# Two products of a layer pipeline moved to other PSUM banks

## The edit

The result of "up" goes to bank 4 (was 5), the turned rows "x3t" of the router to bank 0 (was 4). The lists of waits follow: "up" now waits for "ev" of its own group, and the waits for "Xs" of one group back and "o1" of two groups back go to "ffn0"; "x3t" waits for "x1s" of four groups on and for "eT" and "marked"; "lturn" and "s23" wait for "upm" where they waited for "ev"; "s01" takes the wait for "x3T" from "s23"; "ont" waits for "eT" of its own group. Operations, operands and the planned order are the same.

```diff
--- before.py
+++ after.py
@@ -1026,27 +1026,27 @@
 
         FIRST = {"oT": -10, "x1": 50, "x1s": 52, "x1r": 54, "cn": 60, "xn": 62, "recip": 64}
         BANKS = {"cturn": (3,), "cT": (3,), "y": (0,), "x1": (0,), "cnturn": (3,), "knT": (3,), "k": (1,),
-            "k1": (1,), "v": (2,), "v1": (2,), "xturn": (3,), "xT": (3,), "pk": (4,), "ev": (4,), "up": (5,),
-            "upm": (5,), "h01": (0, 3), "g01": (0, 3), "h23": (1, 2), "g23": (1, 2), "ffn0": (1, 5),
+            "k1": (1,), "v": (2,), "v1": (2,), "xturn": (3,), "xT": (3,), "pk": (4,), "ev": (4,), "up": (4,),
+            "upm": (4,), "h01": (0, 3), "g01": (0, 3), "h23": (1, 2), "g23": (1, 2), "ffn0": (1, 5),
             "ffn1": (1, 5), "lturn": (4,), "lowT": (4,), "xmt": (3,), "qnT": (3,), "q": (3,), "q1": (3,),
             "s01": (0, 3), "cl01": (0, 3), "s23": (2, 4), "cl23": (2, 4), "et01": (0, 2), "eT01": (0, 2),
             "et23": (3, 4), "eT23": (3, 4), "o": (1, 5), "o1": (1, 5), "ont": (4,), "onT": (4,), "gate": (4,),
-            "gl": (4,), "x3t": (4,), "x3T": (4,), "lgt": (0,), "rt": (0,), "rank": (2,), "pos": (2,)}
+            "gl": (4,), "x3t": (0,), "x3T": (0,), "lgt": (0,), "rt": (0,), "rank": (2,), "pos": (2,)}
 
         FREE = {"y": (("x1s", 1, 1), ("g", 2, 2), ("eT", 3, 2),), "cnturn": (("xT", 1, 1), ("eT", 3, 4),),
             "k": (("k1", 1, 1), ("Xs", 2, 1), ("o1", 3, 1),), "cturn": (("knT", 0, 1), ("g", 1, 2),),
             "xturn": (("cT", 0, 1),), "pk": (("lowT", 1, 1), ("eT", 2, 4),),
-            "v": (("g", 1, 4), ("eT", 2, 2), ("pos", 4, 1),), "up": (("Xs", 1, 1), ("o1", 2, 1),),
+            "v": (("g", 1, 4), ("eT", 2, 2), ("pos", 4, 1),), "up": (("ev", 0, 1),),
             "h01": (("knT", -1, 1), ("x1s", -1, 1), ("cl", 1, 2),),
             "h23": (("k1", -1, 1), ("v1", 0, 1), ("cl", 1, 4), ("o1", 2, 1),),
-            "ffn0": (("upm", 0, 1), ("g", 0, 4),), "lturn": (("ev", 0, 1), ("cl", 1, 4), ("gl", 2, 1),),
+            "ffn0": (("Xs", 1, 1), ("o1", 2, 1), ("g", 0, 4),), "lturn": (("upm", 0, 1), ("cl", 1, 4), ("gl", 2, 1),),
             "xmt": (("knT", -2, 1), ("eT", 1, 4),), "q": (("qnT", 0, 1),),
-            "s01": (("x1s", -2, 1), ("q1", 0, 1), ("eT", 1, 2),),
-            "s23": (("ev", -1, 1), ("v1", -1, 1), ("x3T", 2, 1), ("pos", 3, 1),),
+            "s01": (("x1s", -2, 1), ("q1", 0, 1), ("eT", 1, 2), ("x3T", 2, 1),),
+            "s23": (("upm", -1, 1), ("v1", -1, 1), ("pos", 3, 1),),
             "et01": (("g", -1, 2), ("g", -1, 4), ("cl", 0, 4), ("marked", 2, 1),),
             "et23": (("xT", -2, 1), ("g", -1, 2), ("lowT", -1, 1), ("cl", 0, 2), ("gl", 1, 1),),
-            "o": (("Xs", -1, 1), ("o1", 1, 1),), "ont": (("cl", -1, 4), ("x3T", 1, 1),), "gate": (("onT", 0, 1),),
-            "x3t": (("ev", -3, 1), ("eT", -1, 4), ("gl", 0, 1),),
+            "o": (("Xs", -1, 1), ("o1", 1, 1),), "ont": (("cl", -1, 4), ("eT", 0, 4),), "gate": (("onT", 0, 1),),
+            "x3t": (("x1s", -4, 1), ("eT", -1, 2), ("marked", 1, 1),),
             "lgt": (("g", -3, 2), ("cl", -2, 2), ("eT", -1, 2), ("marked", 1, 1),),
             "rank": (("eT", -2, 2), ("pos", 1, 1),)}
         PARTS_OF = {"g": 4, "cl": 4, "eT": 4}
```

## The computation

```python
def _L0_ffn_ref(x, W1, b1, W2, b2, scale):
    lt = x[:, 1:17, :]                      # 16 tokens of each sequence
    even, odd = lt[:, ::2, :], lt[:, 1::2, :]
    m1 = (even[:, :4, :, None] * odd[:, :4, None, :]).reshape(Bx, Hx, Dx)
    m2 = (even[:, 4:, :, None] * odd[:, 4:, None, :]).reshape(Bx, Dx, Hx)
    h = x @ W1.T + scale * einsum('bsd,bhd->bsh', x, m1) + b1   # second order in x: "up"
    h = gelu(h)
    return h @ W2.T + scale * einsum('bsh,boh->bso', h, m2) + b2

def _L1_ffn_ref(x, Wr, br, W1, b1, W2, b2):
    logits = x.reshape(T, D) @ Wr + br      # router, on turned rows of x: "x3t", "x3T", "lgt"
    topk_logits, topk_idx = top_k(logits, 2)
    gates = softmax(topk_logits)
    ...                                     # two of 8 experts for each token

x = x + tanh(g_xattn[0]) * _L0_xattn_ref(_layernorm(x), ctx, ...)
x = x + tanh(g_ffn[0]) * _L0_ffn_ref(_layernorm(x), ...)
x = x + tanh(g_xattn[1]) * _L1_xattn_ref(_layernorm(x), ctx, ...)
x = x + tanh(g_ffn[1]) * _L1_ffn_ref(_layernorm(x), ...)
```

## Where the time went without the edit

| what | before |
|---|---|
| median of 3 runs | 1023.73 us (1021.66 to 1026.86) |
| profiled execution, its own time | 1029.08 us |
| its span in the profile | 1027.3 us |
| TensorE matmul busy | 829.4 us (81%) |
| VectorE busy | 667.0 us (65%) |
| ScalarE busy | 440.3 us (43%) |
| GpSimd busy | 350.3 us (34%) |
| mean granted TensorE clock | 0.895 of full speed |
| 640 to 680 us: TensorE, VectorE, ScalarE busy | 36.23, 36.98, 21.60 of 40 us |

### One profiled run, no edit

One profiled execution on the slowest core, in us unless ns is written; L12 is line 12 of the kernel. 1 busy time (PEld: TensorE's weight loads), 2 busy tenths in 40 slices (PEclk: granted clock), 3 DMA queues, 4 the chain that ended last, 5 costly groups with the idle time before them and its releaser, 6 DMA issues. The chain is left out here.

```text
span 1027.3 us, 32778 instructions
## 1 busy us (share of the span) xinstructions
PE 829.4 (81%) x12147; PEld 675.9 (66%) x12147; DVE 667.0 (65%) x1981; ACT 440.3 (43%) x735; POOL 350.3 (34%) x471
## 2 busy tenths in 40 slices
PE   4677699898989989719889989887888777687891
PEld 2445587786868778616567567566588676677781
DVE  6984477675767667655686899989475754324423
ACT  3463254353535445513435446535353544234440
POOL 4554000000000000012121144554245688756671
PEclk9898799998999989858998899899798899789996
DMA  8466654353544435149999980000222245347664
GB/s 233 125 192 170 163 143 131 108 142 101 144 125 117 137 101 142 55 150 130 143 147 189 142 101 17 19 17 16 71 75 79 85 130 141 108 130 222 173 176 126
DMA packets 125889, 126.27 MB, mean 123 GB/s; under 512 B 15885, under 2 KB 99986, under 8 KB 125616
## 3 DMA queue, kind: packets, MB, share of 16 engines
q1 hardware_dynamic: 121200, 115.80, 50.0%
q0 software_dynamic: 4544, 8.44, 2.4%
HBM read 75.27 MB, written 49.81 MB: 122 GB/s over the span
## 5 line engine op out<-in xcount | busy, mean ns | idle before, releaser
L797 ACT ACTIVATE probs<-psum 128x1024 f32<-128x1024 f32 x64 | 129.2, 2018 | 92.1 <-PE psum L886 92.1
L1372 ACT ACTIVATE hE<-psum,w 128x128 f32<-128x128 f32 x312 | 89.2, 369 | 156.2 <-PE psum L1855 156.2
L861 PE MATMUL psum<-q_stack,window 128*128 128x16 bf16 x4096 | 132.1, 192 | 0.0
L861 PEld LDWEIGHTS psum<-q_stack,window 128*128 128x128 bf16 x4096 | 126.4, 100 | 0.0
L1839 PE MATMUL psum<-sums,hE 128*128 128x128 f32 x624 | 95.3, 300 | 26.5 <-DVE xe L1657 22.6
L1263 POOL DMA_INDIRECT y_rows<-y,y_at x78 | 80.3, 1030 | 90.2 <-DVE y L1647 74.2
L851 PEld LDWEIGHTS psum<-q_content,k_stack 128*128 128x128 bf16 x2048 | 82.5, 101 | 37.5 <-DMA k_stack<-k_scratch 8.6
L1839 PEld LDWEIGHTS psum<-sums,hE 128*128 128x128 f32 x624 | 83.8, 208 | 33.4 <-ACT hE L1372 16.2
L778 POOL COPY v_now<-V_all 128x128 f32 (+1 forms) x64 | 18.9, 296 | 245.0 <-PE psum L877 245.0
L1855 PE MATMUL psum<-xe,w 128*128 128x128 f32 x624 | 92.9, 297 | 10.0 <-POOL w L1273 5.7
L851 PE MATMUL psum<-q_content,k_stack 128*128 128x32 bf16 x2048 | 86.5, 198 | 9.9 <-DMA k_stack<-k_scratch 8.1
(11 more groups left out here) (246 smaller groups left out, 1608.4 us busy)
## 6 DMA issues: line engine op xcount, KB each, us to landing
sums<-w2e SPq DMA_DIRECT2D x78, 256.0 KB
x_rows<-RT SPq DMA_DIRECT2D x2, 8256.0 KB, 72.9
os_scratch<-o_sum SPq DMA_DIRECT2D x64, 128.0 KB, 3.1
q_scratch<-q_part SPq DMA_DIRECT2D x48, 128.0 KB, 2.3
k_scratch<-k_part SPq DMA_DIRECT2D x24, 256.0 KB, 2.9
q_stack<-q_scratch SPq DMA_DIRECT2D x64, 96.0 KB
q_content<-q_scratch SPq DMA_DIRECT2D x64, 96.0 KB
k_stack<-k_scratch SPq DMA_DIRECT2D x64, 96.0 KB
```

The lines of the kernel that those rows point to most:

```text
L797: act.activation(probs[(k + 1) % 2][:, :].rearrange("p (n i) -> p i n", n=BLK), S_ps[(k + 1) % 3].rearrange("p a (i n) -> p (a i) n", n=BL ...
L861: mm = pe.matmul(sv[:, i // 32, i % 32, :], wnd[:, SEQ - 1 - i:SEQ - 1 - i + KEYS], qi[:, i, :], start=False, stop=False, skip_group_check ...
L1372: ins = act.activation(hE[j % 2][:, c, :], hidden(b, j)[:, c * P:(c + 1) * P], ACT.Relu, bias=b1[:, c:c + 1])
```

## Measured

Change in run time: +1.2%.

| measurement | changed, median | before, median | ratio, 95% interval |
|---|---|---|---|
| the one that was forecast, 4 runs each | 1034.08 us (1028.33 to 1042.63) | 1022.69 us (1017.46 to 1026.86) | 1.0123 [1.007, 1.0176] |
| once more, 10 runs | 1033.78 us (1029.37 to 1042.39) | 1025.55 us (33 runs) | 1.0087 [1.005, 1.0123] |
| a third time, on another chip, 10 runs | 1024.74 us (1019.5 to 1035.79) | 1024.04 us (23 runs) | 1.0031 [0.999, 1.0073] |

The forecast was 1020.8 us, with a range from 1016 to 1025.5. The medians are of all executions; the ratios and the averages further down leave out those more than 1.5% above the fastest of the same kernel (1041.1 and 1037.94 us of the 33 of before, 1034.42 us of the 23, 1035.79 us of the last row), and with all of them in, the means of the second row are 1035.2 and 1026.5 us.

A forecast was written before the change was run, and what follows sets the result against it. The prediction took TensorE, in fixed order and nearly always busy, to bound the layer stage. Gains of 2.4 us over five groups plus 0.5 us for the clock gave 1020.8 us, range 1016 to 1025.5.

The forecast's parts named there:

- The wait ahead of "up" goes: TensorE, layer stage: the bank wait for "o1", 9.4 us in five waits, is removed; "up" starts some 2.36 us earlier.
- The idle time moves behind "up": TensorE: the router's turn must wait for statistics x1s, ending at 608.25 us, so most of the 2.36 us is given back.
- The rest of the group gains 0.4 to 0.5 us and hands it on to the next: Turn, "k" and scores come earlier; VectorE passes it on: four groups at 0.45 us, one at 0.6, 2.4 us in all.
- The clock adds or takes some: TensorE behind the gap: turn and "k" may find full clock, some 0.3 us more per group, or half; counted 0.5 us.
- The way to the other side: Gap behind "up" grows to 2.6 us, turn and "k" at half clock, five groups lose about 0.8 us each: 1028 us.

## Review

### Why the prediction was wrong

The main cause of the measured outcome: with the bank wait gone, the second-order product "up" runs some 2.5 us earlier against the work around it (it starts 3.49 us ahead of the last step of the statistics, 0.95 us before), and TensorE's idle time lies behind it, ahead of the turn of the router's rows. That "up" runs early is what costs: with its old wait given back in the new banks the kernel took 1026.82 us, ratio to before 1.0018, where the changed kernel stood at 1033.78 us and 1.0087 on the same chip. And it costs through the idle time behind it: with eight products without use per group put into it, the changed kernel took 1022.14 us (0.9971 of before), and the kernel before, its own idle time filled alike, 1020.03 us (0.9978 of before on another chip), so the two layouts come out alike.

How idle time of about the same length (10.8 us in the four groups in place of 9.4) costs more there is shown only in part. TensorE's half clock has a share: in the changed kernel's slowest profiled execution four groups took 12.2 us more than before, 9.4 us of it longer matmul time at a lower granted clock, and the changed kernel's executions differ with their time at half clock (correlation 0.89). But on average it had 228 us at half clock against 218, and 10 us more at half clock lose at most 5 us (an estimate: "up" took 2.05 us at half clock and 1.02 us at full clock), half of the 9.5 us by which the means differ. The rest has no measured cause.

- The wait ahead of "up" goes, and "up" starts right behind the product before it: right. 9.4 us of waits became 0.4 us.
- The idle time moves behind "up", to the turn of the router's rows, which waits for the statistics: right. 10.8 us of waits in four groups, up to 2.9 us each.
- The rest of the group gains 0.4 to 0.5 us and hands it on to the next, 2.4 us in sum: right only up to the hidden layer, which in the group read closely (the fifth of eight) started 0.40 us earlier against the statistics. Nothing of it was handed on: this group took 37.67 us where it had taken 37.11, and four groups took 152.8 us in the execution with short stretches at half clock, 152.0 before.
- The clock adds or takes some, counted as 0.5 us of gain in all: this is the step that failed, in sign and in size. The prediction asked only whether the turn and k behind the gap would find the full clock. They did (the key projection k took 1.02 us). It did not ask where the half clock would lie instead. It lay 5.9 us behind the gap's end, on the first products of the hidden layer: 3.50 us in place of 1.96 in the same group, a loss of 1.54 us on the path to gelu, against a gain of 0.40; VectorE had other work and the group lost 0.56 us. In that group before, half clock fell on "up", whose end nothing waited for. In two of the four groups before it fell on the hidden layer as well, so over the four groups this move cost 0.8 us and cannot be the whole loss.
- The same step missed that the half clock can last. In the slowest profiled execution it lasted 10.2 us from 617.0 us on and the group took 40.6 us, the one before it 43.2 us; groups of the changed kernel with a short stretch took 37.6 to 37.8 us. Nothing in the sum had a term of this size.
- The way to the other side that was named (the gap grows to 2.6 us, the turn and k run wholly at half clock, 1028 us) had the gap nearly right (2.9 us) and named the clock, but on the wrong products, and was priced below the 1034.08 us measured.
- The banks themselves cost nothing that can be seen: with the router's rows alone in the new bank the ratio was 0.9996 [0.9961, 1.0031].
- The range of 1016 to 1025.5 us was built on a sum of a few tenths of a microsecond per group. Single executions of the kernel before span 1017 to 1041 us and those of the changed one 1019 to 1043; the three executions of before that were at hand, 1021.66 to 1026.86 us, did not show that.

The Trainium skill, page "TensorE: Matmul & The Clock Gate", section "HAM oscillation — how this bites in real kernels", describes a kernel in which a wait for DMA in every iteration sends the array back to its half clock, again and again, and the next products start slow. The traces agree that the fall repeats with each group, and in the kernel before the product right behind the gap of 2.36 us did run slow (2.05 us). In the changed kernel it was otherwise: the products right behind the 2.9 us gap ran at full speed, and those 5.9 us later did not.

What stays open: the idle time is not the only thing that brings the half clock. With the gap of the kernel before filled down to 0.58 us the hidden layer still took 3.55 us, and with the gap of the changed kernel filled it took 3.60 us in one group. It follows the scores, products of 32 rows and 64 columns; whether they bring it was not tried. Nor do single profiles show why some executions get the long stretches: one came with the changed kernel's gap filled, too (40.7 us). The filling did not save its time in the four groups of the profiles: they add up to 154.3 and 153.0 us in the two filled kernels, no less than the 152.0 us of before. What follows them was shorter, 305.6 and 302.8 us, against 308.2 to 314.1 us in the profiles of before, of the changed kernel and of the one with its wait given back; why is not known. The loss itself is 0.3 to 1.2% by the measurement taken. The runs that take it apart were made on the chip where it was 0.9%; on another chip it was not clear of zero (1.0031 [0.999, 1.0073]), and the old wait was not given back there.

### What to carry to other kernels

Removing a wait ahead of a product that nobody is waiting for can just move the idle time; before counting a gain, follow the engine's order to the next wait, and look at what the gap and the half clock will lie on then. Half clock on a product with slack is cheap; on the chain that sets the period the same short stretch cost 0.6 to 1.0 us here. Look at several groups before a mechanism read in one is called the cause: the half clock on the hidden layer was found in kernels without a loss, too. Where a kernel's executions differ by 1% with the granted clock, take the range from many executions and not from three.

### What the runs showed of the hardware

The half clock need not follow a gap at once: in the changed kernel, behind 2.9 us without work, the next products took 0.66 and 1.02 us, full speed, and the granted clock was 0.50 from 614.6 to 618.0 us, 5.6 us after the gap had ended.

What a stretch of 3.4 us at half clock costs depends on where it lies. With it on "up" and k, the group from 601.6 to 638.7 us took 37.1 us before, and as much with the old wait given back in the new banks; with it on the hidden layer the same group took 37.7 and 37.8 us in two executions of the changed kernel, and 37.8 us in the kernel before with its gap filled. For the last of the four periods it was 38.9 and 38.8 us against 39.7 to 39.8 us.

Eight products without use in each of four groups (16 records, 1.95 us) lowered the mean time at half clock of the changed kernel from 228 to 207 us and its median from 1033.78 to 1022.14 us. And the length of a group follows its time at half clock: in one and the same execution groups took 36.3, 37.5 and 40.7 us with none, 3.4 and 10.2 us of it, with VectorE's work unchanged at 34 to 35 us.
